# Attention weights mixed and turned in one product by tiles of ten queries, and value products in four column groups

## The chip, the core and the metric

The program runs on one core of a Trainium2 chip. The metric is the device time of one execution in microseconds. The kernel before took 3057.88 us, the median of three runs (3056.84 to 3058.05).

## The reference

It has three stages: token selection, attention with a mixing of the heads before and after the softmax, and a top-2 mixture of experts. The change touches the attention.

```python
# x: (32, 375, 192); 262 of 375 tokens of each batch element are kept, in order of score
h = _L0_tok_ref(x, gamma, beta, w, b)
# attention on layernorm(h): 12 heads of 16
q, k, v = qkv[0] * SCALE, qkv[1], qkv[2]
attn = jnp.einsum('bhnd,bhmd->bhnm', q, k)
attn = jnp.einsum('bhnm,hg->bgnm', attn, w_l) + b_l[None, :, None, None]
attn = jax.nn.softmax(attn, axis=-1)
attn = jnp.einsum('bhnm,hg->bgnm', attn, w_w) + b_w[None, :, None, None]
out = jnp.einsum('bhnm,bhmd->bnhd', attn, v).reshape(Bq, Nq, Cq)
h = h + (out @ w_proj + b_proj)
# then 8 experts of width 768 on layernorm(h), the best two for each token
```

## The kernel before, in words

Each engine has its own program; semaphores tie them together. First the tokens are ranked and the kept rows scattered to a buffer in HBM by indirect DMAs of GpSimd. Then comes the attention, one batch element of 262 tokens after another, 32 in all. Last come the experts.

In the attention a batch element is a round of `body` with RT = 25 slots. A slot handles one score tile: 128 rows out of 12 x 262 = 3144, rows running over heads and, inside a head, over queries. The mixing by `w_l` is folded into Q: GpSimd multiplies Q (`qs`) by each head's column of `w_l` (`q_scaled`, line 615) into `q_full`, in four groups of three heads; ScalarE rounds a half of a group to fp32r (`q_hi`, line 810), VectorE makes the remainder (`q_lo`, line 1286). Products in fp32r are made exact enough by splitting both sides in a high and a low part.

In slot r, by engine:

- TensorE: `scores` of tile r, five products of 262 columns (line 1004), into bank 0 or 1; it waits for the exponential of tile r - 2, which reads the same bank. Then `turn` of tile r - 3, three transposes of the weights (line 1013). Then `av` for the heads whose tiles are complete (line 1027): nine fp32r products for channels 0 to 127 and six for channels 128 to 191, twice a head. Then, in slots of their own: the transposes of the next element's rows (slot 1), its Q (3) and K (5) projections (line 974), the output projection of the element before (8, line 1037), the V projection (10, line 983), the column sums of V (`vb_in`, 13, line 991), the transposes of the normalized rows (15, line 1045), the router (17, line 1053), the slot counts (22, lines 1058 and 1059).
- VectorE: `row_max` (line 1316), `row_recip` of tile r - 1 (1321), `accumulate` (lines 1337, 1340): every head's value product is multiplied by the channel's entry of `w_w` and added to `oT`; `p_lo_out` (1327), the low part of the turned weights; and the steps of routing.
- ScalarE: `p_hi_out` of tile r - 3 (line 823), the high part of the turned weights; `exp_out` of tile r (816); `row_scale` of tile r - 1 (796), the division by the row's sum; `v_hi_a`, `v_hi_b` (831, 835, 836), the high parts of V; a half of Q in the slots that `HALF_SLOTS` names.
- GpSimd: the low parts of V (`v_lo`, 604, 606), the four groups of Q, the copy of K (625), the normalization (641 to 652), the residual with its bias (632), the rows of the element after next (`hn_make`, 596), and the indirect DMAs of the routing (662), which wait for VectorE's slot numbers.
- SP issues the loads and stores. Ahead of the attention it loads the weights in 67 DMAs (lines 412 to 430), 56 of them of under 1 KB.

The order of the work inside a slot is that of the `body` functions; the slots of the side work are the numbers of two lines:

```python
PROJ, N2T, ROUTE, POS = 8, 15, 17, 22
HN, HNT, QQ, KK, VV, VB = 0, 1, 3, 5, 10, 13
```

Of the kernel before, what the change touches and what calls it, by code (L numbers as in the profile page):

```python
# [4 lines left out]
F32 = mybir.dt.float32  # L5
# [25 lines left out]
TILE = 88  # L31
# [4 lines left out]
ROWS = H * KEEP  # L36
RT = -(-ROWS // 128)
P_RING = 5
CA = 128
# [4 lines left out]
LAG_T, LAG_LO, LAG_AV, LAG_ACC = 3, 3, 5, 6  # L44


def rows_of(r):
    return min(128, ROWS - 128 * r)


def last_tile(h):

    return (KEEP * (h + 1) - 1) // 128


def last_head(r):

    return (128 * r + rows_of(r) - 1) // KEEP


HEAD_PARTS = [(h, 0, h * D) for h in range(CA // D)] + \
    [(h, 1, h * D - CA + twice) for h in range(CA // D, H) for twice in (0, CB)]
W_LOADS = 9 + 8 + 3 * len(HEAD_PARTS) + 2
# [3 lines left out]
GH = 3  # L67
NG = H // GH
GW = GH * KEEP
BL_ROWS = (CB, CB + 32)  # L70

# [12 lines left out]
def build(nc, x, gamma, beta, tok_w, tok_b, w_qkv, b_qkv, w_l, b_l, w_w, b_w, w_proj, b_proj,  # L84
          router_wT, WgT, WuT, WdT, out, xs, who, n_rows):
    outer = ExitStack()
    with outer:
# [70 lines left out]
        p_hi = alloc(att, "p_hi", [TILE, 3, ROWS], F32R)  # L158
        p_lo = alloc(att, "p_lo", [TILE, 3, ROWS], F32R)
        qh = alloc(att, "qh", [128, 4, ROWS], F32R)  # L160
        kT = alloc(att, "kT", [128, 2 * 4 * KEEP], F32R)
        q_full = alloc(att, "q_full", [128, 2, 2, GW])
        w_raw = alloc(att, "w_raw", [128, 2, 3 * C])
        wq = alloc(att, "wq", [128, 4, 2 * DUP + C], F32R)
        vs = alloc(att, "vs", [TILE, 3, 2 * CA + 4 * CB], F32R)
        prob = alloc(att, "prob", [128, P_RING, 3 * TILE])
        hnT = alloc(att, "hnT", [128, 3, KEEP], F32R)
        hn = alloc(att, "hn", [TILE, 3, DUP])
        x_in = alloc(att, "x_in", [TILE, 3, XW])
# [9 lines left out]
        bqk = alloc(att, "bqk", [128, 4], side="right")  # L179
        wl = alloc(att, "wl", [128, 2, H], side="right")  # L180
        blr = alloc(att, "blr", [128, H], side="right")
        ww = alloc(att, "ww", [128, 2, H], side="right")
        bw = alloc(att, "bw", [128, 2], side="right")
        wp = alloc(att, "wp", [128, 2, C], side="right")
        bp = alloc(att, "bp", [TILE, C], side="right")
        rw = alloc(att, "rw", [CH, 2, E], side="right")
# [8 lines left out]
        vb = alloc(att, "vb", [128, 2], side="right")  # L195

# [3 lines left out]
        oT = alloc(att, "oT", [128, 2, KEEP], side="right")  # L200
# [66 lines left out]
        v_psum, v_ready, vb_psum, vb_ready = sem("v_psum"), sem("v_ready"), sem("vb_psum"), sem("vb_ready")  # L267
        vhi_ready, vlo_ready = sem("vhi_ready"), sem("vlo_ready")
# [6 lines left out]
        exp_done, rz_ready, prob_ready = sem("exp_done"), sem("rz_ready"), sem("prob_ready")  # L275
        t_psum, p_hi_ready, p_lo_ready = sem("t_psum"), sem("p_hi_ready"), sem("p_lo_ready")
        u_psum, acc_done = sem("u_psum"), sem("acc_done")
# [96 lines left out]
        HN, HNT, QQ, KK, VV, VB = 0, 1, 3, 5, 10, 13  # L374
# [13 lines left out]
        HALF_SLOTS = {(0, 0): 11, (0, 1): 12, (1, 0): 15, (1, 1): 16, (2, 0): 19, (2, 1): 20, (3, 0): 2, (3, 1): 3}  # L388
        assert all(HALF_SLOTS[g, j] > last_tile(GH * g + GH - 1) for g in range(NG - 1) for j in range(2))
# [6 lines left out]
        def lagging_heads(b, r, lag, prev, this):  # L396


            return [(bb, h, j) for j in range(2) for bb, q in lagging(b, r, lag + j, prev, this)
                    for h in range(H) if last_tile(h) == q]  # L400
# [3 lines left out]
        def _(sp):  # L404
# [7 lines left out]
            half_rows = w_proj[CA:C, :]  # L412
            for dst, src in ((w_raw[:, 0, :], w_qkv[0:CA, :]), (w_raw[0:CB, 1, :], w_qkv[CA:C, :]),
                             (w_raw[CB:CA, 1, :], w_qkv[CA:C, :]),
                             (wp[:, 0, :], w_proj[0:CA, :]), (wp[0:CB, 1, :], half_rows), (wp[CB:CA, 1, :], half_rows),
                             (rw[:], router_wT.rearrange("(j p) n -> p j n", p=CH)),
                             (bv[:], b_qkv[2 * C:3 * C].partition_broadcast(TILE)),
                             (bp[:], b_proj.partition_broadcast(TILE))):
                sp.dma_start(dst, src).then_inc(w_loaded, 16)
            for i in range(2):  # L420
                for p, j, c in ((0, 0, 0), (CB, 0, CB), (0, 1, CA), (CB, 1, CA)):
                    sp.dma_start(bqk[p:p + CB, 2 * i + j:2 * i + j + 1],
                                 b_qkv[i * C + c:i * C + c + CB].rearrange("(p o) -> p o", o=1)).then_inc(w_loaded, 16)
# [1176 lines left out]
```

## Time and profile before

| what | value |
|---|---|
| median of three runs | 3057.88 us |
| the profiled execution, its own time | 3058.79 us |
| its span | 3056.9 us |
| mean granted clock of TensorE | 0.989 of 2.4 GHz |
| selection, until the first scores | about 300 us |
| attention | about 300 to 2106 us |
| experts | about 2150 to 3057 us |

The profile is one execution. "Busy" is the time in which an engine had an instruction under way. Matmuls overlap in the array, so the duration of one is longer than the distance to the next; what a product costs is read from the distance between starts. In a row of the timeline "x5" are five instructions merged, and the time behind the start is from the first's start to the last's end. A product in plain float32 leaves two records (two passes), one in fp32r one.

### The profile page before, as it was taken

Reading aid. Unit: us, or ns where it says so; the run is one execution under the profiler, and the core shown is the slowest. Engines: PE = TensorE matmul, PEld = TensorE weight load, DVE = VectorE, ACT = ScalarE, POOL = GpSimd, SP = SyncE. Lnnn points to the kernel's source line nnn. Section 1 sums busy time; section 2 is a strip of 40 time slices with the busy share of each in tenths; the row PEclk is TensorE's granted clock in tenths of the full one; section 3 lists DMA queues with packets and bytes.
Section 4 is the critical chain, followed back from the end, with each engine's and each line's share of the span. In section 5 each row is a group of like instructions: output and inputs, shape, how many; then the busy total and the mean of one; then the engine's idle time right before and its main releaser. Section 6 shows DMA issues by size and latency. Waiting matters only on the chain.

```text
span 3056.9 us, 68475 instructions
## 1 busy us (share of the span) xinstructions
PE 2693.7 (88%) x19873; PEld 2544.6 (83%) x19874; DVE 2054.4 (67%) x6572; ACT 1771.1 (58%) x4780; POOL 1724.4 (56%) x1851
## 2 busy tenths in 40 slices
PE   0122999999999999999999999996599999999998
PEld 0111999999999999999999999996488888888887
DVE  6773788888888888888888888887433333333332
ACT  0122777777777777777777777775333333333333
POOL 1377466666666666666666666653244444444444
PEclk9999999999999999999999999998799999999999
DMA  3321000000000000000000000004422222222222
GB/s 105 75 66 39 4 22 16 16 19 16 16 20 16 18 20 14 22 16 13 22 16 15 20 16 16 19 11 138 126 37 38 36 36 36 36 36 36 36 37 31
DMA packets 129961, 101.34 MB, mean 33 GB/s; under 512 B 53677, under 2 KB 118858, under 8 KB 129594
## 3 DMA queue, kind: packets, MB, share of 16 engines
q0 software_dynamic: 42032, 41.71, 8.3%
q1 hardware_dynamic: 87690, 56.62, 6.8%
q8 instruction: 129, 2.11, 0.4%
q14 instruction: 110, 0.90, 0.1%
HBM read 58.94 MB, written 39.05 MB: 32 GB/s over the span
## 4 chain that ended last, share of the span: by engine, by line
PE 82%; POOL 4%; DVE 4%; issue 4%; SPq 3%; DMA 2%; ACT 0%; POOLq 0%; DVEq 0%; ACTq 0%
PE bank L1027 22%; PE bank L1142 16%; PE bank L1004 15%; PE bank L1158 9%; PE bank L1013 7%; PE bank L1151 3%; SPq L411 3%; POOL xs L569 3%; PE bank L974 2%; PE bank L1037 2%; PE bank L983 1%; PE bank L991 1%; PE bank L1132 1%; PE bank L1053 1%; POOL who L662 1%
## 5 line engine op out<-in xcount | busy, mean ns | idle before, releaser
L1027 PE MATMUL bank<-p_hi,vs 88*128 88x262 f32 x3456 | 669.2, 302 | 28.4 <-DVE oT L1340 23.4
L1004 PE MATMUL bank<-kT,qh 128*128 128x262 f32 x4000 | 642.2, 291 | 14.0 <-ACT prob L816 8.3
L1004 PEld LDWEIGHTS bank<-kT,qh 128*128 128x128 f32 x4000 | 541.4, 188 | 15.1 <-issue 14.3
L823 ACT ACTIVATE p_hi<-bank 88x384 fp32r<-88x384 f32 (+1 forms) x800 | 382.0, 477 | 280.1 <-PE bank L1013 269.3
L1027 PEld LDWEIGHTS bank<-p_hi,vs 88*128 88x128 f32 x3456 | 489.6, 189 | 54.5 <-issue 46.1
L1142 PE MATMUL bank<-wgu,x_hi 128*128 x1242 | 464.8, 428 | 1.6 <-DVE x_lo L1532 1.4
L914 ACT ACTIVATE sg<-bank 128x256 f32<-128x256 f32 x414 | 159.2, 385 | 522.3 <-PE bank L1142 522.3
L816 ACT ACTIVATE prob<-bank,nmax 128x262 f32<-128x262 f32 (+1 forms) x800 | 378.9, 474 | 134.4 <-DVE nmax L1316 133.8
L1316 DVE TENSOR_REDUCE nmax<-bank 128x1 f32<-128x262 f32 (+1 forms) x800 | 338.8, 424 | 159.9 <-PE bank L1004 138.6
L1538 DVE TENSOR_TENSOR hh<-sg,bank 128x256 f32<-128x256 f32 x414 | 174.4, 421 | 402.9 <-ACT sg L914 402.9
L1327 DVE TENSOR_TENSOR p_lo<-bank,p_hi 88x384 fp32r<-88x384 f32 (+1 forms) x800 | 431.0, 539 | 2.7 <-ACT p_hi L823 2.6
L718 POOL DMA_INDIRECT out<-yo,to_row x138 | 221.0, 1601 | 335.1 <-DVE yo L1545 302.9
L1027 PE MATMUL bank<-p_lo,vs 88*128 88x262 f32 x2304 | 405.1, 284 | 0.0
L796 ACT ACTIVATE prob<-prob,rz 128x262 f32<-128x262 f32 (+1 forms) x800 | 404.8, 506 | 0.4 <-DVE rz L1321 0.4
L662 POOL DMA_INDIRECT who<-who_out,slot_u x192 | 252.9, 1317 | 262.1 <-DVE idc L1429 196.2
L615 POOL TENSOR_TENSOR q_full<-qs,wl 128x786 f32<-128x786 f32 x256 | 381.4, 1510 | 27.8 <-DVE qh L1286 17.8
L1013 PE MATMUL bank<-ident,prob 128*88 128x128 f32 x2400 | 387.6, 270 | 0.0
L1340 DVE SCALAR_TENSOR_TENSOR oT<-bank,ww,oT 128x262 f32<-128x262 f32 x704 | 330.6, 470 | 1.7 <-PE bank L1027 1.7
L1027 PEld LDWEIGHTS bank<-p_lo,vs 88*128 88x128 f32 x2304 | 331.5, 189 | 0.0
L1142 PE MATMUL bank<-wgu,x_lo 128*128 x828 | 329.0, 397 | 0.0
L1158 PE MATMUL bank<-wd,hT 128*128 x1656 | 291.6, 326 | 1.1 <-ACT hT L920 1.1
L1158 PEld LDWEIGHTS bank<-wd,hT 128*128 128x128 f32 x1656 | 276.1, 190 | 14.1 <-issue 1.4
(192 smaller groups left out, 4498.2 us busy)
## 6 DMA issues: line engine op xcount, KB each, us to landing
xe<-x SPq DMA_DIRECT2D x32, 281.2 KB
wgu<-WgT SPq DMA_DIRECT2D x8, 768.0 KB, 13.1
wgu<-WuT SPq DMA_DIRECT2D x8, 768.0 KB, 14.4
wd<-WdT SPq DMA_DIRECT2D x1, 4608.0 KB, 30.6
x_in<-xs SPq DMA_DIRECT2D x32, 133.4 KB
x_res<-xs SPq DMA_DIRECT2D x32, 132.0 KB
out<-hres SPq DMA_DIRECT2D x32, 132.0 KB
n_rows<-n SPq DMA_DIRECT2D x32, 132.0 KB
```

The lines of the kernel that those rows point to most:

```text
L615: pool.tensor_tensor(q_full[:, g % 2, j, :].rearrange("p (h n) -> p h n", h=GH), qs[:, j, :].unsqueeze(1).to_broadcast([128, GH, KEEP]), w ...
L796: nc.scalar.activation(prob[0:n, r % P_RING, 0:KEEP], prob[0:n, r % P_RING, 0:KEEP], ACT.Copy, scale=rz[0:n, r:r + 1]).then_inc(prob_ready, 1)
L816: nc.scalar.activation(prob[0:n, r % P_RING, 0:KEEP], bank[at][0:n, 0:KEEP], ACT.Exp, bias=nmax[0:n, r:r + 1], accum_out=zsum[0:n, r:r + 1 ...
L823: nc.scalar.activation(p_hi[:, :, 128 * r:128 * r + n], bank[2 + at][0:TILE, 0:384].rearrange("p (t q) -> p t q", t=3)[:, :, 0:n], ACT.Cop ...
L1004: ins = pe.matmul(bank[side(odd, r)][0:n, 0:KEEP], qh[:, q, 128 * r:128 * r + n], kT[:, (4 * odd + k) * KEEP:(4 * odd + k + 1) * KEEP], st ...
L1013: ins = pe.transpose(bank[2 + at][0:TILE, 128 * t:128 * t + n], prob[0:n, r % P_RING, TILE * t:TILE * t + TILE], ident[0:n, 0:n])
L1027: ins = pe.matmul(bank[4 + j][:, 0:KEEP], vs[:, t, part], p[:, t, at], start=(n == 0 and t == 0), stop=(n == len(products) - 1 and t == 2))
L1142: ins = pe.matmul(bank[k][:, 0:2 * PF].rearrange("p (w f) -> p w f", w=2), xT, wgu[:, :, bass.ds(at * F + tile * E * F + k * PF, PF)], sta ...
L1158: ins = pe.matmul(bank[7][:, 0:C], hT[:, c, :], wd[:, bass.ds(at * (F // 128 * C) + c * C, C)], start=(c == 0), stop=(c == F // 128 - 1))
L1316: dve.tensor_reduce(nmax[0:n, r:r + 1], bank[at][0:n, 0:KEEP], AX.X, ALU.max, negate=True).then_inc(max_done, 1)
L1327: dve.tensor_tensor(p_lo[:, :, span], bank[2 + at][0:TILE, 0:384].rearrange("p (t q) -> p t q", t=3)[:, :, 0:n], p_hi[:, :, span].bitcast( ...
L1340: ins = dve.scalar_tensor_tensor(out=oT[:, j, :], in0=bank[4 + j][:, 0:KEEP], scalar=ww[:, j, h:h + 1], in1=oT[:, j, :], op0=ALU.mult, op1 ...
```

## The change

- **Tiles by queries.** A score tile is now all 12 heads of QT = 10 queries: 120 rows, in order head by head. There are RT = 27 tiles (the last has two queries; its other rows are computed and not used). Q is laid out in that order, in four groups of 7, 7, 7 and 6 tiles.
- **Mixing and turning in one product.** The matrix `mix` (121 x 120) has `w_w` on the positions of equal queries and `b_w` in its last row. VectorE scales its rows by 1/sum of the tile (`mix_scaled`, into `wz`). `mix_turn` multiplies the unscaled exponentials (121 rows, the last of ones) by it, in plain float32: three products of 120 columns give the weights mixed over the heads, divided, with their bias and turned. ScalarE copies them to `pT` (`p_out`). The high and low parts, `row_scale`, `accumulate` and `vb_in` are gone.
- **Value products.** V is kept with 32 columns per head (`vp`, 16 of them zero). Once half of the queries is turned (tiles 0 to 13, 14 to 26), one slot does all its value products in float32: 3 quads of heads x 3 key tiles x 4 heads, each head of a quad in its own 32 columns of the array (`tile_position`). The first half goes in slot 18, the second in slot 4 of the next round. `oT_out` copies a half's sums.
- **Around it.** The output projection has three products per row tile for two, since `wp` has 32 rows per head. `HALF_SLOTS` has other slots for the last two groups of Q. The weights come laid out from the host, in two DMAs for 67; the reordering of `w_w`, `w_proj` and the biases is done there.

The core of the diff:

```diff
+QT = 10
+ROWS = H * QT
+RT = -(-KEEP // QT)
...
+SPLIT = (RT + 1) // 2
+HALVES = ((0, SPLIT, 0, SPLIT * QT), (SPLIT, RT - SPLIT, SPLIT * QT, KEEP - SPLIT * QT))
...
+QUAD = 4
+QUADS = H // QUAD
+COLS = 32
...
-        HALF_SLOTS = {(0, 0): 11, (0, 1): 12, (1, 0): 15, (1, 1): 16, (2, 0): 19, (2, 1): 20, (3, 0): 2, (3, 1): 3}
+        AV = (18, 4)
+        HALF_SLOTS = {(0, 0): 11, (0, 1): 12, (1, 0): 15, (1, 1): 16, (2, 0): 24, (2, 1): 25, (3, 0): 0, (3, 1): 7}
...
+            sp.dma_start(early[:], early_w).then_inc(w_loaded, 16)
+            sp.dma_start(late[:], late_w).then_inc(w_loaded, 16)
...
-                    pool.tensor_tensor(q_full[:, g % 2, j, :].rearrange("p (h n) -> p h n", h=GH),
-                                       qs[:, j, :].unsqueeze(1).to_broadcast([128, GH, KEEP]),
-                                       wl[:, j, GH * g:GH * g + GH].unsqueeze(2).to_broadcast([128, GH, KEEP]),
+                    pool.tensor_tensor(q_full[:, g % 2, j, 0:n * ROWS].rearrange("p (r h q) -> p r h q", r=n, h=H),
+                                       qs[:, j, GT * QT * g:GT * QT * g + QT * n].rearrange("p (r q) -> p r q", r=n).unsqueeze(2).to_broadcast([128, n, H, QT]),
+                                       wl[:, j, :].unsqueeze(1).unsqueeze(3).to_broadcast([128, n, H, QT]),
                                        ALU.mult).then_inc(q_full_ready, 1)
...
+            def p_out(b, r, at):
+                n, half = queries_of(r), half_of(r)
                 act.wait_ge(t_psum, b * RT + r + 1)
+                if r == HALVES[half][0]:
+                    wait(act, u_psum, QUADS * (2 * (b - 1) + half + 1))
+                nc.scalar.activation(pT[:, :, :, QT * r:QT * r + n],
+                                     bank[2 + at][0:TILE, 0:3 * H * n].rearrange("p (t h q) -> p t h q", t=3, h=H),
+                                     ACT.Copy).then_inc(p_ready, 1)
...
+            def mix_turn(b, r, at):
+                n = queries_of(r)
+                pe.wait_ge(wz_ready, b * RT + r + 1)
+                wait(pe, p_ready, b * RT + r - 1)
+                moving = wz[0:ROWS + 1, (b * RT + r) % Z_RING, :].rearrange("p (h q) -> p h q", h=H)[:, :, 0:n]
                 for t in range(3):
+                    ins = pe.matmul(bank[2 + at][0:TILE, H * n * t:H * n * (t + 1)].rearrange("p (h q) -> p h q", h=H),
+                                    prob[0:ROWS + 1, (b * RT + r) % P_RING, TILE * t:TILE * t + TILE], moving, start=True, stop=True)
                 ins.then_inc(t_psum, 1)
...
+            def av(b, p, s, odd):
+                first, count, at, n = HALVES[p]
+                pe.wait_ge(v_ready, b + 1)
+                pe.wait_ge(p_ready, b * RT + first + count)
+                if s == 0:
+                    wait(pe, oT_ready, 2 * (b - 1) + p + 1)
+                for t in range(3):
+                    for i in range(QUAD):
+                        h = QUAD * s + i
+                        ins = pe.matmul(bank[4 + p][COLS * i:COLS * i + COLS, n * s:n * s + n], vp[:, odd, t, h, :], pT[:, t, h, at:at + n],
+                                        start=(t == 0), stop=(t == 2), tile_position=(0, COLS * i))
                 ins.then_inc(u_psum, 1)
...
+            def mix_scaled(b, r):
+                dve.wait_ge(rz_ready, b * RT + r + 1)
+                wait(dve, t_psum, b * RT + r - Z_RING + 1)
+                dve.tensor_scalar(wz[:, (b * RT + r) % Z_RING, :], mix, rz[:, r:r + 1], None, ALU.mult).then_inc(wz_ready, 1)
+            def oT_out(b, p):
+                first, count, at, n = HALVES[p]
+                dve.wait_ge(u_psum, QUADS * (2 * b + p + 1))
+                wait(dve, proj_psum, b)
+                dve.tensor_copy(oT[:, :, at:at + n], bank[4 + p][:, 0:QUADS * n].rearrange("p (k q) -> p k q", k=QUADS)).then_inc(oT_ready, 1)
```

How the order moves, first on TensorE before, in slots 12 to 14 of a round. L1004 is `scores`, L1013 `turn`, L1027 `av`, L991 `vb_in`:

```order
L1004 MATMUL bank<-kT,qh 128x262 x5
L1013 MATMUL bank<-ident,prob 88x128 x3
L1027 MATMUL bank<-p_hi,vs 128x262 x3
L1027 MATMUL bank<-p_lo,vs 128x262 x3
L1027 MATMUL bank<-p_hi,vs 128x262 x3
L991 MATMUL bank<-ones,v 128x1 x3
L991 MATMUL bank<-ones,v 64x1 x3
L1004 MATMUL bank<-kT,qh 128x262 x5
L1013 MATMUL bank<-ident,prob 88x128 x3
L1027 MATMUL bank<-p_hi,vs 128x262 x3
L1027 MATMUL bank<-p_lo,vs 128x262 x3
```

TensorE in the changed kernel, slots 16 to 19. L968 is `scores`, L979 `mix_turn`, L1019 the router, L993 `av`:

```order
L968 MATMUL bank<-kT,qh 120x262 x5
L979 MATMUL bank<-wz,prob 88x120 x3
L968 MATMUL bank<-kT,qh 120x262 x5
L979 MATMUL bank<-wz,prob 88x120 x3
L1019 MATMUL bank<-late,n2T 88x8 x4
L1019 MATMUL bank<-late,n2T 86x8 x2
L968 MATMUL bank<-kT,qh 120x262 x5
L979 MATMUL bank<-wz,prob 88x120 x3
L993 MATMUL bank<-pT,vp 32x140 x36
L968 MATMUL bank<-kT,qh 120x262 x5
L979 MATMUL bank<-wz,prob 88x120 x3
```

Before, nearly every slot had value products behind its transposes; now most slots have scores and the mixing product alone, and 36 value products stand in a row in one.

ScalarE before, around two halves of Q. L816 is `exp_out`, L796 `row_scale`, L810 `q_hi`, L823 `p_hi_out`:

```order
L816 ACTIVATE prob,zsum<-bank,nmax 128x262
L796 ACTIVATE prob<-prob,rz 128x262
L810 ACTIVATE qh<-q_full 128x786
L823 ACTIVATE p_hi<-bank 88x3x128
L816 ACTIVATE prob,zsum<-bank,nmax 128x262
L796 ACTIVATE prob<-prob,rz 128x262
L810 ACTIVATE qh<-q_full 128x786
```

ScalarE in the changed kernel at the same halves. L804 is `exp_out`, L799 `q_hi`, L813 `p_out`:

```order
L804 ACTIVATE prob,zsum<-bank,nmax 120x262
L799 ACTIVATE qh<-q_full 128x840
L813 ACTIVATE pT<-bank 88x36x10
L804 ACTIVATE prob,zsum<-bank,nmax 120x262
L799 ACTIVATE qh<-q_full 128x840
```

The scaling is gone, and the copy of the turned tile now writes 36 runs of ten elements for three of 128.

## Rows read from the trace of the kernel before

**Rows 1.** The page: span, and busy time of each engine.
```profile
span 3056.9 us, 68475 instructions
PE 2693.7 (88%) x19873; PEld 2544.6 (83%) x19874; DVE 2054.4 (67%) x6572; ACT 1771.1 (58%) x4780; POOL 1724.4 (56%) x1851
```
**Rows 2.** Stretch table: stretch, length, busy of each engine, clock, DMA share, GB/s.
```profile
1000.00:1500.00 500.00, 491.13 (x4142) 482.74 (x4142) 430.87 (x1389) 382.04 (x1064) 326.85 (x320) 1.00 0.08 18
```
**Rows 3.** Timeline of TensorE, one batch: start, length, instruction.
```profile
1001.84 1.50 PE L983 MATMUL bank<-wq,hnT 128*88 128x192 f32 x15
...
1005.23 0.77 PE L1004 MATMUL bank<-kT,qh 128*128 128x262 f32 x5
1005.84 0.49 PE L1013 MATMUL bank<-ident,prob 128*88 128x128 f32 x3
1006.09 0.61 PE L1027 MATMUL bank<-p_hi,vs 88*128 88x262 f32 x3
...
1006.90 0.79 PE L1004 MATMUL bank<-kT,qh 128*128 128x262 f32 x5
...
1007.77 0.61 PE L1027 MATMUL bank<-p_hi,vs 88*128 88x262 f32 x3
...
1008.94 1.16 PE L991 MATMUL bank<-ones,v 88*128 88x1 f32 x12
1010.03 0.88 PE L1004 MATMUL bank<-kT,qh 128*128 128x262 f32 x5
...
1058.17 1.50 PE L983 MATMUL bank<-wq,hnT 128*88 128x192 f32 x15
```
**Rows 4.** Timeline of TensorE: output projection and router, each with what follows.
```profile
996.16 2.12 PE L1037 MATMUL bank<-wp,oT 128*88 128x192 f32 x12
997.98 0.91 PE L1004 MATMUL bank<-kT,qh 128*128 128x262 f32 x5
...
1018.05 1.03 PE L1053 MATMUL bank<-rw,n2T 96*88 96x8 f32 x12
1018.93 0.86 PE L1004 MATMUL bank<-kT,qh 128*128 128x262 f32 x5
```
**Rows 5.** Groups by line: count, busy, mean ns of one, idle before it.
```profile
L1037 PE MATMUL bank<-wp,oT 128*88 128x192 f32 (+1 forms) x384 | 67.7, 326 | 0.6 <-DVE oT L1340 0.6
...
L983 PE MATMUL bank<-wq,hnT 128*88 128x192 f32 (+1 forms) x480 | 49.2, 256 | 2.0 <-DVE kT L1293 2.0
```
**Rows 6.** Timelines of ScalarE and TensorE: copy, exponential, half of Q, and waits.
```profile
1010.75 0.49 PE L1013 MATMUL bank<-ident,prob 128*88 128x128 f32 x3
...
1011.27 0.49 ACT L823 ACTIVATE p_hi<-bank 88x384 fp32r<-88x384 f32 x1 [1.55 <-PE bank L1013]
1011.66 0.47 ACT L816 ACTIVATE prob<-bank,nmax 128x262 f32<-128x262 f32 x1
...
1012.12 0.51 ACT L796 ACTIVATE prob<-prob,rz 128x262 f32<-128x262 f32 x1
...
1014.19 0.85 ACT L810 ACTIVATE qh<-q_full 128x786 fp32r<-128x786 f32 x1
1014.94 0.65 ACT L802 ACTIVATE n2T<-bank 96x262 f32<-96x262 f32 x2
...
311.24 0.48 ACT L816 ACTIVATE prob<-bank,nmax 128x262 f32<-128x262 f32 x1
...
311.95 2.52 PE L1004 MATMUL bank<-kT,qh 128*128 128x262 f32 x10 [8.26 <-ACT prob L816]
```
**Rows 7.** Timeline of VectorE: the maximum of a score tile.
```profile
1010.95 0.43 DVE L1316 TENSOR_REDUCE nmax<-bank 128x1 f32<-128x262 f32 x1 [0.35 <-PE bank L1004]
```
**Rows 8.** Waits between 400 and 2000 us: who for whom, total, times, longest.
```profile
PE bank L1027 <- DVE oT L1340: 22.4, 34, 0.7
```
**Rows 9.** Timeline of GpSimd: a group of Q, and the residual.
```profile
1011.56 2.96 POOL L615 TENSOR_TENSOR q_full<-qs,wl 128x786 f32<-128x786 f32 x2
1019.07 2.08 POOL L632 TENSOR_TENSOR x_res<-x_res,bp 88x192 f32<-88x192 f32 x3 [4.55 <-DMA x_res<-xs]
```

More of the change, by code:

```diff
@@ L41, with queries_of, half_of, tiles_of @@
 DUP = CA + 2 * CB
[L44 to L69, printed above, removed]
-BL_ROWS = (CB, CB + 32)
+LAG_T = 3
+SPLIT = (RT + 1) // 2
+HALVES = ((0, SPLIT, 0, SPLIT * QT), (SPLIT, RT - SPLIT, SPLIT * QT, KEEP - SPLIT * QT))
+def queries_of(r):
+    return LAST if r == RT - 1 else QT
+def half_of(r):
+    return int(r >= SPLIT)
+QUAD = 4
+QUADS = H // QUAD
+COLS = 32
+GT = 7
+NG = -(-RT // GT)
+GW = GT * ROWS
+BL_ROWS = (CB, CB + 32)
+def tiles_of(g):
+    return min(GT, RT - GT * g)
+EARLY = {"w_raw": 2 * 3 * C, "bv": C}
+LATE = {"bqk": 4, "wl": 2 * H, "blr": H, "mix": ROWS, "wp": QUADS * C, "bp": C, "rw": 2 * E}
+def columns(table, name):
+    names = list(table)
+    at = sum(table[n] for n in names[:names.index(name)])
+    return slice(at, at + table[name])
 T = B * KEEP
@@ L394, in halves, with value_steps, values_over @@
                     if at + behind == r and (nxt if g < NG - 1 else this and prev)]
-        def lagging_heads(b, r, lag, prev, this):
-            return [(bb, h, j) for j in range(2) for bb, q in lagging(b, r, lag + j, prev, this)
-                    for h in range(H) if last_tile(h) == q]
+        def value_steps(b, r, prev, this):
+            return [(bb, p, s) for bb, p, have in ((b, 0, this), (b - 1, 1, prev)) if have and r == AV[p] for s in range(QUADS)]
+        def values_over(b, r, prev, this):
+            return [(bb, p) for bb, p, have in ((b, 0, this), (b - 1, 1, prev)) if have and r == AV[p] + 1]
         @block.sync
@@ L1067, in body @@
                     for bb, q in lagging(b, r, LAG_T, prev, this):
-                        turn(bb, q, side(odd, r, LAG_T))
-                    for bb, h, j in lagging_heads(b, r, LAG_AV, prev, this):
-                        av(bb, h, j)
+                        mix_turn(bb, q, side(odd, r, LAG_T))
+                    for bb, p, s in value_steps(b, r, prev, this):
+                        av(bb, p, s, bb % 2)
                     if nxt and r == HNT:
@@ L1439, in body @@
                         row_recip(bb, q)
[L1440 to L1443 removed]
+                        mix_scaled(bb, q)
+                    for bb, p in values_over(b, r, prev, this):
+                        oT_out(bb, p)
                     if nxt and r == HNT + 1:
```

264 lines of the change are left out of this document (86 added, 178 removed).

## The prediction

> **What bounds the kernel now.** I read the busy shares first, then the stretch table, and then TensorE's instructions in order of time for one batch. TensorE is busy for 88% of the span [rows 1], and inside the attention stage for 491.13 of 500 us [rows 2]; VectorE has 430.87, ScalarE 382.04 and GpSimd 326.85 us there. So the attention stage is TensorE's: its time per batch is the sum of what TensorE issues, plus a little waiting. One batch takes 56.33 us, from one value projection (1001.84) to the next (1058.17) [rows 3]. There are 32 such batches, about 1,800 us. The selection ahead of them and the experts behind them keep their instructions, but for start-up work told below. All prices are start to start, since the shown durations of matmuls overlap.
>
> **What TensorE loses and gains per batch** [rows 3, 4].
> - The transposes of the weights go: a tile's three take 1005.84 to 1006.09, 0.25 us, and 25 tiles 6.2 us.
> - The old value products go: a head has six products in 0.81 us (1006.09 to 1006.90) and nine in 1.17 us (1007.77 to 1008.94), so twelve heads take 23.8 us. The column sums of V go too: 1008.94 to 1010.03, 1.1 us.
> - Score tiles: 27 instead of 25, each 0.61 us (1005.23 to 1005.84): +1.2 us.
> - The projection gets nine products for six. Six take 996.16 to 997.98, 1.82 us, in 12 records: 0.152 us a record of 192 columns. 18 records for 12: +0.9 us.
> - The product that mixes and turns is in plain float32. The projection shows what that means: 384 records for 32 x 6 products, two passes each, where the fp32r value projection has 480 for 32 x 15, one each [rows 5]. By columns (0.152 / 192 = 0.79 ns) a pass of 120 columns takes 0.095 us; the router's passes, with 8 columns and a stationary tile of 88, still take 0.88 / 12 = 0.073 us (1018.05 to 1018.93) [rows 4], so the load of 88 columns hides. Between these bounds and a seam of some 10 ns (a 262-column fp32r product takes 0.122 us) I take 0.103: 6 passes are 0.62 us, 26 full tiles 16.1 and the last, of two queries, 0.44. Together 16.6 us, where the transposes took 6.2: +10.4 us.
> - The new value products are 72 in float32, 144 passes, of 140 or 122 columns. No row shows column groups. One after another they cost 0.79 x 140 = 0.111 and 0.096 us a pass, 14.9 us per batch: the upper bound. All four groups of a slot beside each other give a quarter, 3.7 us: the lower bound. I take half, 7.5 us. The reason: the two passes of one product need the same columns of the array and so follow each other; if passes start in program order, the second pass of one group can run beside the first of the next, and nothing more. To this comes 1.0 us for four changes between whole array and groups, each with the tail of the last product exposed (three transposes are busy for 0.49 us, 0.24 more than they take to issue). So 8.5 us for 23.8: -15.3 us.
>
> The Trainium skill, in TensorEngine Tiling, section Key Properties, says that changing the tiling mode drains TensorE. By that the four seams are certain and the 1.0 us is their price; without it the sum would be 1.0 us per batch lower. No run here shows it yet.
>
> TensorE's own work: +10.4 + 1.2 + 0.9 - 15.3 - 1.1 = **-3.9 us per batch**.
>
> **The waits.** A score tile is written into one of two banks, so scores r + 2 wait for the exponential of r. ScalarE's order in a slot is: copy out the turned tile r - 3, then exponential r, then perhaps a half of Q. Let S be the start of scores r. The new product is issued from S + 0.61 to S + 1.23. Transposes issued in 0.25 release their copy 0.52 after their start (1010.75 to 1011.27), so 0.27 behind their issue [rows 6]; the copy now starts at S + 1.50. The copy holds ScalarE for 0.39 us (1011.27 to 1011.66) at 384 elements, 0.37 at 360; the exponential starts at S + 1.87. VectorE's maximum is no limit: it starts 0.92 behind the start of scores (1010.03 to 1010.95) and takes 0.43, so S + 1.35 [rows 7]. Scores start 0.71 behind the start of the exponential that they wait for (311.24 to 311.95) [rows 6]: S + 2.58 for two slots, 1.29 a slot, against 1.23 of TensorE's own. A slot with nothing else in it loses 0.06 us; with some 15 such slots 0.9 us. Where a half of Q is rounded, ScalarE needs 0.46 (exponential, 1011.66 to 1012.12) + 0.37 + 0.77 (1014.19 to 1014.94, for 3% more elements) = 1.60 us, 0.31 more than the slot. There are eight; a long piece of TensorE (projection, value slot) covers two: 1.9 us. What goes is the wait for the accumulation, 22.4 us over 28 batches, 0.8 us [rows 8]. Net +2.0 us per batch.
>
> **Costed at nothing.** VectorE loses the low parts and the accumulation and gets a small product per tile, so it falls well under TensorE; ScalarE loses the scaling by 1/sum and the rounding of V. Neither was the bound. The 65 small weight loads that become two went by on SP's queue while GpSimd scattered rows; nothing waited for them last; without that cover, fewer of them could only help. The clears ahead of the first batch change by a microsecond or two. In a slot, GpSimd's Q products now cover 840 or 720 elements in runs of ten; they are hidden as long as GpSimd (326.85 of 500 us, so 36.8 per batch) keeps its room.
>
> **Sum.** -3.9 + 2.0 = -1.9 us per batch, times 32 = -61 us. The profiled execution took 3058.79 us (span 3056.9; the median of the runs is 0.9 us lower), so **2998 us**.
>
> **The rivals.**
> - *Four groups at once.* If the passes of all groups of a slot overlap, the value products cost 3.7 + 1.0 us, 3.8 less per batch, -122 us: 2876 us. For it: the groups share neither columns nor output partitions. Against: the two passes per product. The Trainium skill, in TensorE: Matmul & The Clock Gate, section The mechanism, has products of different groups starting about 4 ns apart, but also says that matmuls start and end strictly in order. By its measured 2.38 times for three groups my 14.9 us would be 6.3 and the whole about 2960 us; by its order rule it stays at my half. No row here has a column group.
> - *Groups one after another* (the other side). If each pass waits for the one ahead, the value products cost 14.9 + 1.0 us, 7.4 more per batch: +237, so 3235 us, slower. The point from which it decides: -1.9 is used up at 10.4 us for the value products, 0.072 us a pass. A part overlap (0.080 a pass, 11.5 us) gives 3094 us. For it: 32-column tiles leave little to stream per load, and the router's passes never went under 0.073 us.
> - *The copy in runs of ten.* ScalarE writes the mixed tile in 36 runs of 10 elements; before they were 3 runs of 128. If that costs 0.2 us more, the loop above grows by 0.1 a slot: 2.7 us per batch, +86, 3084 us, slower. Against: ScalarE's times in the trace go by element count.
> - *GpSimd becomes the bound.* Two Q products of 786 elements take 2.96 us [rows 9]. If runs of ten double them, GpSimd has 36.8 - 1.6 + 12 = 47 us of work per batch, and with waits like the one for the residual's load (4.55 us before 1019.07) about 56: no difference, 3050 us.
> - *The change doesn't do what it says.* The instruction order shows 36 products back to back, so only their overlap is open, the two cases above.
>
> **How the numbers follow.** Half overlap 0.45 (2998); four at once 0.20 (2876); little or no overlap 0.20 (3094 to 3235); slow copy 0.10 (3084); GpSimd 0.05 (3050). A measurement of this kernel tells 0.2% (6 us) from no change. Faster: most of the first case, all of the second, some of the last: 0.64. Within 0.2%: 0.05. Slower: 0.31. The range, 2860 to 3170, takes in four at once and part overlap, and leaves out the serial end and a faster sum still, together some 0.15 to 0.2. The likeliest case alone would be 2950 to 3050.
>
> **What would show it.** Right: value projections some 54.4 us apart; three mixing products in 0.62 us; the 72 passes of a value slot in about 4 us; ScalarE and VectorE each at 0.7 busy or less; short waits of scores for the exponential. Wrong: a value slot of 2 us or of 8; a mixing tile over 0.7 us; waits of scores for the exponential above 0.2 us in nearly every slot; or TensorE waiting for Q or for the normalized rows, that is, for GpSimd.

## The result, and the profile after

The changed kernel takes **2943.94 us** (median of four runs, 2942.59 to 2945.79), the kernel before 3057.36 on the same chip (3056.52 to 3058.05): ratio 0.963, interval 0.9613 to 0.9646. The change is faster by 113 us; 2998 was forecast.

The page: span and busy times, which answer to [rows 1].

```profile
span 2942.2 us, 70386 instructions
PE 2496.1 (85%) x21633; PEld 2292.9 (78%) x21634; DVE 1861.0 (63%) x5996; ACT 1475.8 (50%) x4076; POOL 1624.2 (55%) x1788
```

The stretch table, as [rows 2]:

```profile
1000.00:1500.00 500.00, 465.40 (x4882) 440.63 (x4881) 401.81 (x1297) 319.72 (x924) 314.68 (x322) 1.00 0.08 18
```

TensorE falls from 491 to 465 us of 500: it waits more often now. The timeline of TensorE over one batch, as [rows 3, 4]:

```profile
1000.70 1.47 PE L946 MATMUL bank<-hnT,wq 128*128 128x262 f32 x10
...
1002.62 0.78 PE L979 MATMUL bank<-wz,prob 121*88 121x120 f32 x6
1003.16 0.85 PE L968 MATMUL bank<-kT,qh 128*120 128x262 f32 x5
1003.85 0.78 PE L979 MATMUL bank<-wz,prob 121*88 121x120 f32 x6
...
1015.52 0.85 PE L968 MATMUL bank<-kT,qh 128*120 128x262 f32 x5
...
1017.13 0.84 PE L968 MATMUL bank<-kT,qh 128*120 128x262 f32 x5
...
1026.34 2.35 PE L993 MATMUL bank<-pT,vp 88*32 88x140 f32 x72
1028.63 0.88 PE L968 MATMUL bank<-kT,qh 128*120 128x262 f32 x5
...
1034.07 0.84 PE L968 MATMUL bank<-kT,qh 128*120 128x262 f32 x5 [1.39 <-ACT prob L804]
...
1050.07 2.08 PE L993 MATMUL bank<-pT,vp 88*32 88x122 f32 x72
1052.08 0.86 PE L968 MATMUL bank<-kT,qh 128*120 128x262 f32 x5
...
1053.32 1.47 PE L946 MATMUL bank<-hnT,wq 128*128 128x262 f32 x10
```

- A batch takes 52.62 us (1000.70 to 1053.32), 3.7 less than before; 32 times that is 118 us. Over the 25 to 27 whole batches between 400 and 1900 us (from one value projection to the next) the mean goes from 56.39 to 52.83 us, 3.6 less, which makes 114. So the whole result is there: the first mixing products start at 315.4 us where the first transposes did at 314.3.
- The two value slots take 2.29 us (1026.34 to 1028.63) and 2.01 (1050.07 to 1052.08): 4.3 us per batch, where I had put 8.5. That is 32 ns a pass.
- A tile's mixing takes 0.54 us and the scores behind it 0.69 (1002.62, 1003.16, 1003.85): 1.23 us a slot, as forecast, with the seam on the other side.
- Behind a half of Q a slot is 1.61 us (1015.52 to 1017.13).

So, with the other terms as forecast, TensorE's own work came down by 3.9 + 4.2 = 8.1 us per batch, but the batch only by 3.7. By difference, waiting grew by 4.4 us, where +2.0 was forecast. The table of waits, from 400 to 1900 us (28.5 batches), names 3.1 us of waiting a batch. It counts from the modelled end of a matmul and so is short: a slot of 1.61 us, 0.38 over 1.23, stands in it with 0.15 us or not at all. The batch shown has four of these, 1.5 us together, and others that run 1.34 us for 1.23.

```profile
PE bank L968 <- ACT prob L804: 48.4, 73, 1.8
PE bank L1011 <- POOL n L649: 25.3, 28, 0.9
PE bank L955 <- DVE hres L1305: 8.3, 27, 0.7
PE bank L968 <- DVE qh L1250: 5.3, 28, 0.2
```

Where the 1.39 us at 1034.07 comes from stands in the timelines of VectorE and of GpSimd ahead of it:

```profile
1029.54 0.43 DVE L1274 TENSOR_REDUCE nmax<-bank 120x1 f32<-120x262 f32 x1 [1.27 <-PE bank L968]
1029.89 0.15 DVE L1278 RECIPROCAL rz<-zsum 120x1 f32<-120x1 f32 x1
1030.07 1.28 DVE L1283 TENSOR_SCALAR wz<-late,rz 128x120 f32<-128x120 f32 x1
1031.28 0.58 DVE L1290 COPY oT<-bank 128x420 f32<-128x420 f32 x1
...
1032.20 0.48 DVE L1336 TENSOR_TENSOR dl<-mx 88x3 f32<-88x3 f32 x1
```

```profile
1029.85 2.82 POOL L612 TENSOR_TENSOR q_full<-qs,late 128x720 f32<-128x720 f32 x2
```

The scaling of `mix` is 0.28 us long in most slots; this one starts 0.2 us behind the start of GpSimd's Q product and ends with it, at about 1031.3. Behind it in VectorE's queue are the copy of the sums and the routing steps, and behind those the next row maximum (1032.90), the exponential, and the scores. Over the whole program the 864 scalings (`wz`) have a mean of 512 ns. The prediction had costed VectorE at nothing. The Trainium skill, in SBUF — State Buffer, section Who interferes with whom, says that VectorE and GpSimd share one pair of ports, that a `tensor_scalar` in a two-port mode or a VectorE instruction with two SBUF inputs can contend for it, and that the later one is blocked for the whole instruction of the other. These rows agree with it.

### The profile page after: what moved, and what is told of

It is laid out like the page before. It is cut to its first block, busy times and chain, and to the rows that moved or that the text cites. A ratio compares the mean times of both kernels' runs of the same rounds, so it can differ in the third digit from the quotient of the medians.

```text
span 2942.2 us, 70386 instructions
## 1 busy us (share of the span) xinstructions
PE 2496.1 (85%) x21633; PEld 2292.9 (78%) x21634; DVE 1861.0 (63%) x5996; ACT 1475.8 (50%) x4076; POOL 1624.2 (55%) x1788
## 4 chain that ended last, share of the span: by engine, by line
PE 56%; DVE 16%; issue 11%; POOL 10%; SPq 3%; DMA 2%; ACT 2%; POOLq 0%; DVEq 0%; ACTq 0%
PE bank L1105 16%; PE bank L1121 9%; PE bank L968 8%; PE bank L979 6%; PE bank L993 5%; PE bank L1003 3%; PE bank L1114 3%; PE bank L946 3%; DVE nmax L1274 3%; SPq L432 3%; POOL n L649 3%; POOL xs L573 3%; DVE wz L1283 3%; DVE qh L1250 2%; DVE rz L1278 1%
## 5 line engine op out<-in xcount | busy, mean ns | idle before, releaser
L968 PE MATMUL bank<-kT,qh 128*120 128x262 f32 x4320 | 730.1, 299 | 85.6 <-ACT prob L804 60.0
L968 PEld LDWEIGHTS bank<-kT,qh 128*120 128x120 f32 x4320 | 569.4, 183 | 138.3 <-issue 130.7
L979 PE MATMUL bank<-wz,prob 121*88 121x120 f32 x5184 | 668.2, 264 | 1.3 <-DVE wz L1283 1.3
L813 ACT ACTIVATE pT<-bank 88x360 f32<-88x360 f32 (+1 forms) x864 | 399.6, 462 | 444.0 <-PE bank L979 440.2
L979 PEld LDWEIGHTS bank<-wz,prob 121*88 121x88 f32 x5184 | 594.3, 157 | 2.5 <-DVE wz L1283 2.5
L1274 DVE TENSOR_REDUCE nmax<-bank 120x1 f32<-120x262 f32 x864 | 366.1, 424 | 267.3 <-PE bank L968 254.1
L612 POOL TENSOR_TENSOR q_full<-qs,late 128x840 f32<-128x840 f32 (+1 forms) x256 | 403.6, 1599 | 161.2 <-DVE qh L1250 133.5
L804 ACT ACTIVATE prob<-bank,nmax 120x262 f32<-120x262 f32 x864 | 408.2, 472 | 133.2 <-DVE nmax L1274 130.5
L1283 DVE TENSOR_SCALAR wz<-late,rz 128x120 f32<-128x120 f32 x864 | 442.2, 512 | 30.8 <-DVE rz L1278 0.3
L1250 DVE TENSOR_TENSOR qh<-q_full,qh 128x840 fp32r<-128x840 f32 (+3 forms) x256 | 259.3, 1014 | 10.5 <-ACT qh L799 6.4
L799 ACT ACTIVATE qh<-q_full 128x840 fp32r<-128x840 f32 (+1 forms) x256 | 222.9, 872 | 9.0 <-POOL q_full L612 9.0
```

Of the source, the lines that this page charges most:

```text
L612: pool.tensor_tensor(q_full[:, g % 2, j, 0:n * ROWS].rearrange("p (r h q) -> p r h q", r=n, h=H), qs[:, j, GT * QT * g:GT * QT * g + QT * ...
L799: nc.scalar.activation(qh[:, 2 * j, g * GW:g * GW + n], q_full[:, g % 2, j, 0:n], ACT.Copy).then_inc(qh_hi, 1)
L804: nc.scalar.activation(prob[0:ROWS, (b * RT + r) % P_RING, 0:KEEP], bank[at][0:ROWS, 0:KEEP], ACT.Exp, bias=nmax[0:ROWS, r:r + 1], accum_o ...
L813: nc.scalar.activation(pT[:, :, :, QT * r:QT * r + n], bank[2 + at][0:TILE, 0:3 * H * n].rearrange("p (t h q) -> p t h q", t=3, h=H), ACT. ...
L968: ins = pe.matmul(bank[side(odd, r)][0:ROWS, 0:KEEP], qh[:, q, ROWS * r:ROWS * r + ROWS], kT[:, (4 * odd + k) * KEEP:(4 * odd + k + 1) * K ...
L979: ins = pe.matmul(bank[2 + at][0:TILE, H * n * t:H * n * (t + 1)].rearrange("p (h q) -> p h q", h=H), prob[0:ROWS + 1, (b * RT + r) % P_RI ...
```

## The experiments

Twelve kernels ran. The kernel before took 3060.05 to 3063.7 us beside them, so ratios to it are compared; 0.001 is 3.1 us. The changed kernel stands at 0.963. Means over batches are taken as above, between 400 and 1900 us.

### A. The column groups: what makes the value slot short

Order of the loops only:

```diff
-                for t in range(3):
-                    for i in range(QUAD):
+                for i in range(QUAD):
+                    for t in range(3):
```

> The changed kernel with the two loops of the value products swapped: the three key tiles of one head in a row, then the next head, so that six passes in a row use the same 32 columns. Theory A (passes start in order, one that needs busy columns holds all behind it): only the seams between heads overlap, a slot of 72 passes of 140 columns takes 6.7 to 8 us for 2.3, and the batch about 10 us more: some 3250 us. Theory B (passes for one column group queue for themselves while others go on): the slot stays at 2.3 to 2.6 us, the time within 20 us of 2944.

That order, with all heads of a quad in one column group (the sums of three of four are lost):

```diff
+ins = pe.matmul(bank[4 + p][0:COLS, n * s:n * s + n], ..., tile_position=(0, 0))
```

> As with swapped loops, but all heads use the first 32 columns of the array and the first 32 output partitions; the value sums of three of four heads are lost. If column groups are what makes the value slot short, this is the serial price: 72 passes of 0.111 and 0.096 us, 8.0 and 6.9 us a slot, 10.6 us more per batch than 4.3: about 3280 us. If 32-column stationary tiles are cheap for themselves, whatever the groups, the slot stays at 2.3 us and the time at 2944 us.

That order, with two groups in turn (`c = COLS * (i % 2)`; the sums of two of four heads are lost). The kernels with one and with two groups also clear the two banks of sums once, ahead of the first batch.

> Head outside as in the two runs before with that order (four groups 3025 us with slots of 3.79 and 3.37 us, one group 3277 us with 8.70 and 7.62), and the four heads of a quad in two column groups in turn, so that heads 2 and 3 overwrite the sums of 0 and 1, whose output is lost. Theory A (products of different groups run beside each other as far as the queue reaches): half way between, slots near 5 to 6 us and 3090 to 3170 us. Theory B (two groups give nothing over one, the gain needs all four): 3260 us or more.

| kernel | the two value slots | per pass of 140 | median us | ratio, interval |
|---|---|---|---|---|
| changed, heads inside | 2.29 + 2.01 us | 32 ns | 2943.94 | 0.963 (0.9613 to 0.9646) |
| four groups, head outside | 3.79 + 3.37 | 53 ns | 3025.06 | 0.9884 (0.9867 to 0.99) |
| two groups, head outside | 4.68 + 4.11 | 65 ns | 3050.83 | 0.9957 (0.994 to 0.9974) |
| one group, head outside | 8.70 + 7.62 | 121 ns | 3277.32 | 1.0709 (1.0691 to 1.0727) |

The timelines, value slot and what follows, head outside with four groups:

```profile
1003.73 3.87 PE L993 MATMUL bank<-pT,vp 88*32 88x140 f32 x72
1007.52 0.88 PE L968 MATMUL bank<-kT,qh 128*120 128x262 f32 x5
```

with two:

```profile
1014.57 4.75 PE L994 MATMUL bank<-pT,vp 88*32 88x140 f32 x72
1019.25 0.88 PE L968 MATMUL bank<-kT,qh 128*120 128x262 f32 x5
```

with one:

```profile
1036.77 8.77 PE L993 MATMUL bank<-pT,vp 88*32 88x140 f32 x72
1045.47 0.86 PE L968 MATMUL bank<-kT,qh 128*120 128x262 f32 x5
```

The run with four groups came between its theories, the one with two groups faster than either expected. Shown: with one column group the kernel is slower than before, so the groups carry the change. Two groups are 1.86 times as fast as one. With four, the order counts: 2.3 times with the six passes of a head in a row, 3.8 times with the heads inside, although the products are the same. By columns, a quarter of 72 x 140 x 0.79 ns is 1.99 us, so in the changed kernel the four groups run fully beside each other, with 0.30 us for both seams of the slot. The single records of a slot say the same: in the changed kernel four passes start within 20 to 30 ns, then none for some 90 to 100 ns; with one group each pass starts some 119 ns behind the last; with two groups two start in that time, though six passes of one group stand in a row in the program. So the two passes of one product do follow each other in a group, but other groups' passes do not wait for them when they stand near enough in the order. That a limited reach over the waiting products is what holds four groups at 53 ns with the head outside is an inference; no run varied the reach. Two groups with neighbours in different groups were not run. The Trainium skill, in TensorEngine Tiling (Array Packing), section Key Properties, says that changing the tiling mode drains TensorE; the rows here leave no more than 0.30 us for the two changes of a slot.

With one group the slots are 12.0 us per batch longer, 385 in all, but the time is 330 longer by the ratio: part of a longer slot is covered by work that others waited with.

### B. VectorE's scaling beside GpSimd

Same scaling, in a form with an accumulator whose sum nobody reads:

```diff
-dve.tensor_scalar(wz[...], mix, rz[:, r:r + 1], None, ALU.mult)
+dve.tensor_scalar(wz[...], mix, rz[:, r:r + 1], 0.0, ALU.mult, ALU.add, accum_out=wsum[:, 0:1])
```

> The changed kernel, but the scaling of the mixing matrix on VectorE also sums its result (a sum nobody uses). Theory A: in the changed kernel this instruction takes 0.28 us when GpSimd is idle and waits up to 3.9 us (mean 0.51) for a GpSimd instruction under way, because its form uses a port that both share; the form with a sum does not. Then its mean falls to 0.25 to 0.35 us, the wait of scores for the exponential near the routing steps (1.4 us at 1034.07 in the changed kernel) goes, and the batch gets 1 to 1.6 us shorter: 2895 to 2915 us. Theory B: the long ones are a cost of VectorE's own, whatever GpSimd does: the mean stays near 0.5 us and the time at 2944 us, or the time grows with the extra read of the sum.

Measured 2921.74 us, ratio 0.9549 (0.9533 to 0.9564), so 25 us under the changed kernel by the ratios. Instructions of one tile, with count and minimum, median and maximum in ns, are for the changed kernel

```profile
L1283 DVE TENSOR_SCALAR wz<-late,rz x768: 281/283/3894, 400.5 to 1897.8; 128x120 f32<-128x120 f32 x192
```

and with the accumulator

```profile
L1284 DVE TENSOR_SCALAR_CACHE_REDUCE wz<-late,rz x779: 336/337/342, 399.8 to 1898.7; 128x120 f32<-128x120 f32 x195
L1284 DVE DVE_READ_ACCUMULATOR wz<-late,rz x779: 79/83/88, 400.0 to 1899.0; 128x1 f32 x195
```

The typical one is longer by 55 ns plus the read of the accumulator, yet none exceeds 342 ns, and the kernel is faster. The waits of scores for the exponential fell from 48.4 to 28.5 us of 1500. So the waits for GpSimd's instructions were real time; theory A held in kind, with 25 us for the 29 to 49 of its range.

Then the scaling on ScalarE, behind the exponential (`activation(wz, mix, Copy, scale=rz)`):

> The scaling of the mixing matrix by 1/sum, 28 a batch, moved from VectorE to ScalarE behind each exponential. Theory A (VectorE's scaling costs time only where it stands beside GpSimd's work): its long ones are gone, VectorE's busy time falls by 440 us and the row maxima come sooner, but ScalarE pays some 0.25 to 0.3 us in a slot in which it has exp 0.5 and copy 0.46 and often a half of Q of 1.6: 2920 to 2960 us. Theory B (ScalarE is the engine that ends the crowded slots): each of the eight slots with a half of Q gets longer by the added 0.25 us or more, 64 us in all: 2990 to 3030 us.

Measured **2887.62 us**, ratio 0.9437 (0.9421 to 0.9453), the fastest kernel here, 59 us under the changed one. The stretch table:

```profile
1000.00:1500.00 500.00, 477.37 (x5128) 455.73 (x5127) 304.32 (x1089) 394.19 (x1222) 320.55 (x329) 1.00 0.09 19
```

A batch takes 51.16 us (value slots at 1002.28 and 1053.44). VectorE is at 0.61 and ScalarE at 0.79 of the stretch. Slots behind a half of Q do grow, to 1.9 us, but the waits for GpSimd's normalized rows and for the residual are gone, and no wait for the exponential in that batch exceeds 0.53 us. Theory A held in kind; the time lies 32 us under its range. Not all of the 59 us is the meeting with GpSimd: the scaling also leaves VectorE's queue (busy 304 of 500 us for 402), and no run tells the two parts from each other.

### C. The slots of Q's halves: a detour that showed the same thing twice

I first took the crowded neighbours in `HALF_SLOTS` for a cause of the waits and spread them.

```diff
-{(0, 0): 11, (0, 1): 12, (1, 0): 15, (1, 1): 16, (2, 0): 24, (2, 1): 25, (3, 0): 0, (3, 1): 7}
+{(0, 0): 10, (0, 1): 12, (1, 0): 17, (1, 1): 18, (2, 0): 22, (2, 1): 24, (3, 0): 3, (3, 1): 4}
```

> The changed kernel with the halves of Q rounded in slots 10, 12, 17, 18, 22, 24, 3 and 4 for 11, 12, 15, 16, 24, 25, 0 and 7. Theory A: a half of Q beside an otherwise empty slot holds ScalarE over the slot and makes scores two slots later wait (slots of 1.61 us instead of 1.25); in slots with a long piece of TensorE it costs nothing. Four of the eight move behind such a piece: 1.0 to 1.5 us less per batch, 2895 to 2915 us. Theory B: what bounds those slots is VectorE or the round trip of score tile, maximum and exponential whatever ScalarE does beside it: within 10 us of 2944.

Measured 3040.46 us, ratio 0.9933 (0.9916 to 0.995): 93 us slower than the changed kernel, outside both theories. TensorE's timeline:

```profile
1015.91 0.84 PE L968 MATMUL bank<-kT,qh 128*120 128x262 f32 x5
1016.59 0.78 PE L979 MATMUL bank<-wz,prob 121*88 121x120 f32 x6
1019.48 0.84 PE L968 MATMUL bank<-kT,qh 128*120 128x262 f32 x5 [2.11 <-ACT prob L804]
...
1021.58 1.42 PE L968 MATMUL bank<-kT,qh 128*120 128x262 f32 x5 [0.16 <-ACT prob L804]
1022.79 1.40 PE L979 MATMUL bank<-wz,prob 121*88 121x120 f32 x6
1023.86 1.43 PE L968 MATMUL bank<-kT,qh 128*120 128x262 f32 x5
```

A wait of 2.11 us, and shortly behind it rows at the lower clock (a slot of 2.28 us, 1021.58 to 1023.86, for 1.24) up to 1027.4. Three runs took this apart: group 1 alone moved; the other three moved; all moved, with the accumulator form of B.

> The changed kernel with only the halves of Q of group 1 moved, from slots 15 and 16 to 17 and 18, one of them now beside the value products; the other six stay. In the run with all of them moved, VectorE's low half came behind the value products and the scores of two slots later stood 2.11 us, behind which 6 us of scores and mixing products ran at the lower clock. Theory A (this pair makes the wait, and the wait the fall of the clock): near that run, 3030 to 3045 us, with the half speed rows behind the first value slot. Theory B (the other pairs, or all of them together, make it): 2940 to 2960 us and a stretch clock of 1.00.

> The changed kernel with the halves of Q of groups 0, 2 and 3 at the slots of the slow run (10, 12, 22, 24, 3, 4) and group 1 left at 15 and 16: the mirror of the run before. Theory A (group 1 alone is to blame): within 15 us of the changed kernel's 2944, slightly faster if a half that has two slots of its own costs less than two neighbours. Theory B (the others are to blame): above 3000 us.

> All of the Q halves moved as in the slow run, and VectorE's scaling written with an accumulator, so that it doesn't stand beside GpSimd's work. Theory A (the long wait of the scores there is a scaling or a route step that stands beside GpSimd's work): the wait of 2.1 us shrinks under 1.4, the clock stays up and the time is near 2920 to 2935 us. Theory B (the wait is VectorE's own queue at that place: a low half, route steps and oT in one slot): the wait and the half speed rows stay, 3015 to 3030 us.

| run | us | ratio, interval | `dl` on VectorE, median ns | PE for the exponential, us of 1500 | clock 1000:1500 |
|---|---|---|---|---|---|
| changed | 2943.94 | 0.963 (0.9613 to 0.9646) | 483 | 48.4 | 1.00 |
| all moved | 3040.46 | 0.9933 (0.9916 to 0.995) | 1268 | 104.2 | 0.97 |
| group 1 moved | 3018.8 | 0.9861 (0.9843 to 0.9879) | 1268 | 70.3 | 0.96 |
| the others moved | 2986.0 | 0.9761 (0.9744 to 0.9777) | 483 | 90.0 | 1.00 |
| all moved, accumulator | 3021.67 | 0.9881 (0.9865 to 0.9898) | 1268 | 113.5 | 0.98 |

Group 1 carries the long wait and the fall of the clock (71 us over the changed kernel), the others 40 us of waits with the stretch's clock at 1.00. With all moved, 19 of 26 batches have rows at the lower clock and last 56.4 us; the 7 without last 55.2, for 52.8 in the changed kernel. So the larger part of the 93 us is waiting; the clock costs, by these means, some 27 us. With group 1 alone every batch has such rows, so its 71 us can't be split like that. Neither of the first two expectations held whole: group 1 alone was milder than expected, and the others were not free. The wait of over 2 us stayed with the accumulator form (theory B of that run), since the blocked instruction is another. VectorE and GpSimd with group 1 moved:

```profile
1002.86 1.02 DVE L1250 TENSOR_TENSOR qh<-q_full,qh 64x840 fp32r<-64x840 f32 x1
...
1004.22 1.27 DVE L1336 TENSOR_TENSOR dl<-mx 88x3 f32<-88x3 f32 x1
...
1005.71 0.42 DVE L1274 TENSOR_REDUCE nmax<-bank 120x1 f32<-120x262 f32 x1
```

```profile
1004.02 2.83 POOL L612 TENSOR_TENSOR q_full<-qs,late 128x720 f32<-128x720 f32 x2 [2.13 <-DVE qh L1250]
```

`dl` subtracts three columns from three. It takes 1.27 us because it comes 0.2 us behind the start of a 1.4 us Q product of GpSimd. The row of GpSimd shows that it had waited 2.13 us for the moved half to free its buffer, which brought the two together. The next row maximum is queued behind it.

### D. Moving TensorE's work into or out of waits

The kernel with the accumulator, with `N2T, ROUTE, POS` at 16, 18, 23 for 15, 17, 22:

> The kernel whose scaling has an accumulator (2922 us), with the transposes of the normalized half a slot later (16 for 15) and the router and the positions with them. TensorE stood 0.79 us a batch there for GpSimd's normalized rows. Theory A (a wait of TensorE ahead of which nothing else is late is time): 32 times 0.8 less, 2890 to 2902 us. Theory B (the slots behind it are bound by the exponential, so that the wait only moves): 2915 to 2928 us.

2919.02 us, ratio 0.9534 (0.9518 to 0.955) against 0.9549 (0.9533 to 0.9564) without: no difference that these intervals show. The wait for GpSimd is gone from the table of waits, and that for the exponential grew from 28.5 to 53.9 us of 1500. Theory B held: the wait moved, as a routing step again stands beside a Q product (median of `dl` 926 ns for 492).

The fastest kernel, with the first part's value products at the slots behind two halves of Q:

```diff
-        AV = (18, 4)
+        AV = ((25, 26, 26), (4, 4, 4))
```

The copy of these sums (`oT_out`) goes from slot 19 to slot 0 of the next round with them.

> The kernel with the scaling on ScalarE (2888 us), and the three quads of value products of the first query part moved from slot 18 to slots 25, 26 and 26, behind the two halves of Q of group 2, where a slot lasts 1.88 us for 1.24 of TensorE's work. Theory A (there TensorE waits for ScalarE, so the products cost nothing): up to 2 times 0.64 us a batch less, 2845 to 2865 us. Theory B (ScalarE is behind by then as a whole and the time it needs is what counts): the same within 10 us, since ScalarE's work is unchanged.

2939.91 us, ratio 0.9596 (0.958 to 0.9612): 49 us *slower*, against both theories. Waits of TensorE, of 1500 us:

```profile
PE bank L975 <- ACT prob L804: 53.2, 113, 0.7
PE bank L1031 <- DVEq L1350: 25.0, 28, 1.2
```

In the two slots it does what was meant: no wait for the exponential stands behind them. But the slot counts now wait 0.8 to 1.2 us for VectorE's one-hot chain, and the scores behind them 0.72 us. Behind the two waits the clock falls in many batches:

```profile
1084.59 0.34 PE L1031 MATMUL bank<-ohs,upper 88*88 88x24 f32 x2 [0.78 <-DVEq L1350]
...
1085.80 0.84 PE L975 MATMUL bank<-kT,qh 128*120 128x262 f32 x5 [0.72 <-ACT prob L804]
...
1087.51 1.43 PE L975 MATMUL bank<-kT,qh 128*120 128x262 f32 x5
```

Of 27 batches, 13 have such rows of 1.43 us for 0.84 and last 53.6 us; the 14 without last 52.1, for 51.0 in the fastest kernel, which has no such row between 400 and 1900 us. So the 49 us are in part the added waits, 1.1 us a batch, and in part, some 0.7 us a batch in the mean, the lower clock. I read the wait of the counts as cover that had gone, and moved the counts a slot later:

> The run before last (value products of the first part at slots 25 and 26; 2940 us) with the positions a slot later, 23 for 22. TensorE stood 1.04 us a batch there for VectorE's one-hot chain, which the value slot at 18 had covered. Theory A (that wait is what the moved products cost): 32 times 1.0 and the falls of the clock behind it gone, 2885 to 2910 us, so no better than with them at slot 18. Theory B (the products at 25 and 26 are covered by ScalarE and the wait only hid it): under 2870 us.

2960.43 us, ratio 0.9671 (0.9654 to 0.9687), slower still; neither theory. Timelines of VectorE and GpSimd:

```profile
1037.96 1.38 DVE L1348 TENSOR_TENSOR ohs<-oh 88x24 f32<-88x24 f32 x1
1039.38 1.34 DVE L1349 TENSOR_TENSOR ohs<-ohs,valid 88x24 f32<-88x24 f32 x1
1040.86 0.43 DVE L1281 TENSOR_REDUCE nmax<-bank 120x1 f32<-120x262 f32 x1
```

```profile
1037.88 2.81 POOL L612 TENSOR_TENSOR q_full<-qs,late 128x720 f32<-128x720 f32 x2
```

Two steps on 24 columns, 0.18 us each in the fastest kernel, last as long as the two Q products beside them. The row maximum comes 2.4 us late, and TensorE stands 2.27 us (1042.05). In more than half of the batches only the first step is long (medians 1348 and 180 ns), and TensorE stands about 2 us all the same; with the counts at 22 both were (1374 and 1342). With the value slot at 18, VectorE had waited 1.74 us for TensorE, and the two steps came at 1008.94, behind the Q products (1005.97 to 1008.78). The counts' own wait was a symptom: with them later, the same delay stopped the scores. Here 17 of 27 batches have rows at the lower clock (53.9 us a batch, the others 52.4).

## Why the prediction was right in direction and short by half in size

- **TensorE bounds the attention, its time per batch is the sum.** Right: the shorter batch period gives 118 us by the one batch read, and the whole result is 113.
- **Value products, 8.5 us.** The mis-sized term: 4.3 us. The step that failed is "the second pass of one group can run beside the first of the next, and nothing more". The rival of four groups at once was the true mechanism, at 32 ns a pass; the serial end, 121 ns, appears with one group. The seams were put at 1.0 us per batch; 0.30 and 0.27 us are left for them. On the rule of the Trainium skill, in TensorE: Matmul & The Clock Gate, section The mechanism, that products start and end strictly in order: these runs do not agree as to the starts. With two groups and six passes of one in a row, starts in order would leave only the seams to overlap; a slot takes 4.68 us for 8.70 with one. The 2.38 times that the same page measures for three groups (section Measured speedup vs the span model) is passed by 3.8 for four.
- **Mixing product.** Right: 1.23 us a slot with the scores.
- **Waits, +2.0 us.** Too low: +4.4. The loop over ScalarE was right in kind, 1.61 us behind a half of Q. The step that failed is "VectorE ... gets a small product per tile, so it falls well under TensorE": its share fell little, from 0.86 to 0.80 of the stretch, where at most 0.7 was forecast, and small steps of its queue that stand beside GpSimd's end the longest waits (1.39 us at 1034.07). Of these waits the accumulator form gave back 0.8 us a batch (25 / 32), the move to ScalarE 1.8 in all (59 / 32).
- The two misses have opposite signs, -4.2 and +2.4 us a batch, and so the total is off by only 54 us. That it is not off by more is luck. Two of the prediction's own signs of being wrong appeared: a value slot of 2 us, and TensorE waiting for the normalized rows.
- **Runs of ten.** Rightly held unlikely: the copy takes 462 ns for 360 elements, as against 0.49 us for 384 [rows 6], and a pair of Q products 3.23 us for 840 elements against 2.96 for 786 [rows 9]. GpSimd is busy for 315 of 500 us and is not the bound, but for 0.9 us a batch TensorE waits for its rows, which the sum had at nothing. No run takes back the mixing product or the order of Q alone; their prices are read from the rows.
- **Start-up.** One microsecond, as said.

## What to carry to other kernels

Price narrow products in four column groups at a quarter of their serial time when neighbours in the order are in different groups, and put the loop over groups inside; with two groups half was nearly reached (65 ns for 121) even with the loop outside. When VectorE and GpSimd both work on SBUF, look at the maximum of each small VectorE instruction, not its mean share: a step of 0.2 us lasts as long as the GpSimd instruction that it meets, and everything behind it in VectorE's queue is late, so shares hide it. Moving such work to an engine that doesn't share with GpSimd was worth more than any move of slots; and a slot table tuned around such meetings is brittle: of six other tables none gained what could be measured, and five lost time.

## What the runs showed of the hardware

- Four column groups in float32: 32, 53, 65 and 121 ns a pass of 140 columns, by the number of groups and the order.
- A three-column subtraction of VectorE takes 0.14 to 1.41 us, by what GpSimd does; a scaling in the form with an accumulator never more than 0.342 us.
- The clock. Granted was 1.00 in the stretch 1000:1500 (2.4 GHz) with a wait of 1.39 to 1.52 us in nearly each batch (changed kernel; the other three groups moved). The changed kernel has one fall between 400 and 1900 us, behind its one wait of 1.76 us:

```profile
1880.64 0.84 PE L968 MATMUL bank<-kT,qh 128*120 128x262 f32 x5 [1.76 <-ACT prob L804]
...
1882.31 1.43 PE L968 MATMUL bank<-kT,qh 128*120 128x262 f32 x5
```

Shorter waits can do it where two stand close together: 0.8 to 1.2 us and then 0.72 us, in 13 of 27 batches (part D), and once 1.01 and then 1.45 us with the other three groups moved. Behind waits of 2.1 us and more, rows at 1.2 GHz appear often, but not always: with all halves moved and the accumulator, the wait is 2.18 us in each of two batches, and in the one (1004.29) the rows behind keep their speed, in the other (1222.92) they don't. Timeline of the latter:

```profile
1222.92 0.85 PE L969 MATMUL bank<-kT,qh 128*120 128x262 f32 x5 [2.18 <-ACT prob L805]
1224.99 1.32 PE L969 MATMUL bank<-kT,qh 128*120 128x262 f32 x5 [0.34 <-ACT prob L805]
1226.10 1.41 PE L980 MATMUL bank<-wz,prob 121*88 121x120 f32 x6
```

What decides between the two stays open.
